# First group's x1 made turned by TensorE, wo turned by VectorE, and a new order at the first group's end

## The chip, the cores and the metric

The kernel runs on one core of one Trainium2 chip. The metric is the device time of one execution in microseconds (us). The median of three runs of the kernel before is 446.29 us (445.64 to 446.54).

## The reference

For 64 sequences of 64 tokens with 512 features, a layer per sequence and causal attention over 16 heads, both added to their input:

```python
# layer 0: each batch b takes one of 200 matrices (64x64) over its tokens
x = x + einsum('bct,bcd->bdt', x, weights[conditions])
# layer 1: attention with 16 heads of 32
q, k, v = heads(x @ Wq.T), heads(x @ Wk.T), heads(x @ Wv.T)
q = q * minimum(attention_precision, 4.0)
scores = where(causal, einsum('bhqd,bhkd->bhqk', q, k) / sqrt(32), min)
out = einsum('bhqk,bhkd->bhqd', softmax(scores), v)
x = x + merge(out) @ Wo.T
```

## The kernel before

**Groups.** The 64 sequences are worked in eight groups of eight (512 tokens). Group g's layer, projections, scores and attention lie in section g; its output projection (o0 to o3) lies in section g + 1. TensorE's program is fully unrolled. VectorE and ScalarE run sections 1 to 6 as a loop of two rounds of three sections (L491, L742), GpSimd (POOL) loops over them one by one.

**The layer.** Each sequence's 64x64 matrix is loaded into `w_sb`, the identity is added (`add_eye`), and TensorE multiplies it with `x_sb` into `score` (`half_layer`, L770; two halves of four sequences). The result, x1, is copied to an x1 buffer `gens[...]`.

**High and low parts.** All projections run as three products of two rounded parts: high times low, low times high, high times high (`product`, L804). ScalarE writes the high part, VectorE the low part. The projections need x1 turned (features on partitions: `x1T`). In later groups VectorE turns blocks of 32x32 (`turn_x1`), 16 transfers on SP put the blocks in place (`move_x1T`), and `x1T_hi`, `x1T_lo` split them. In the first group TensorE turns it instead (`transpose_x1_0`, L794): 16 transposes through an identity, once x1 is copied out of PSUM, two PSUM banks in turn, split by `x1T_high_0` and `x1T_low_0`.

**Weights.** wq, wk and wo are turned by TensorE in the first section (`transpose_weight`, L757, four transposes for each of four column blocks), split by `weight_high` and `weight_low`. wv is turned by VectorE (`turn_wv`), moved by 16 transfers (`move_wv`) and split (`wv_hi`, `wv_lo`).

**Attention.** `scores` (L872) writes scores, VectorE masks them (`mask_scores`) and takes the maxima, POOL subtracts (`shift`), ScalarE takes exp, VectorE sums, POOL normalises, VectorE turns the probabilities (`turn_prob`) into `probT`, four transfers put them in place (`move_prob`), and `attend` (L900) multiplies with V.

**What sets the order.** Every engine's order is written out by hand; each waits in order on semaphores. PSUM has four banks for weights and projections (table `FIRST` for the first section, two banks in turn in `STEADY`), two of them in `av`, and four banks for `score`. A fill waits until its bank's former content is emptied. SP issues its transfers in program order: in the first section x of group 1, four of its eight w matrices, wo, the wv moves, then x of group 2, x1T moves and the first probability moves between them. ScalarE and POOL queues issue some of group 0's w loads, POOL the other four of group 1. In the last step of the first section PE waits for `wo` blocks 2 and 3 to be emptied before `attend`.

## Time and profile before

| | us |
|---|---|
| median of three runs | 446.29 (445.64 to 446.54) |
| profiled execution | 445.32 |
| its span (first to last instruction) | 443.6 |
| TensorE busy | 435.1 (98%) |
| VectorE busy | 282.9 (64%) |
| ScalarE busy | 129.5 (29%) |
| GpSimd busy | 129.9 (29%) |

The profile is of one execution. A busy share of 98% on TensorE means that the other engines' idle time costs nothing in most places; the places to look at are the first stretches of the span, where TensorE waits. Matmuls are pipelined, so rows that follow each other overlap by a little: the distance from start to start is the cost of one, not its duration.

### The profile page before, as it was taken

The page shows a single profiled execution, that of the slowest core. Times are in us where ns is not written, and L with a number is a line of the kernel's source. Part 1 is how long each engine was busy: PE and PEld are TensorE (multiplying, and loading weights), DVE is VectorE, ACT ScalarE, POOL GpSimd, SP SyncE. Part 2 cuts the span into 40 slices and gives each one's busy share as a digit, 9 for nine tenths or more (in the row PEclk, how much of TensorE's full clock was granted, in tenths as well). Part 3 has the DMA queues.
Part 4 walks back from the last instruction along what each step waited for, and adds up shares of the span by engine and source line. Part 5 has one row for each costly group of instructions (what it writes and reads, how often), then busy time and mean ns, then how long its engine had stood idle before and what let it go on. Part 6 is the DMA issues. An engine that isn't in the chain of part 4 may idle for free.

```text
span 443.6 us, 13487 instructions
## 1 busy us (share of the span) xinstructions
PE 435.1 (98%) x5876; PEld 349.7 (79%) x5876; DVE 282.9 (64%) x354; ACT 129.5 (29%) x207; POOL 129.9 (29%) x80
## 2 busy tenths in 40 slices
PE   7899999999999999999999999999999999999997
PEld 6787776888878888788887888788887788888876
DVE  2739995588537865378635885468844686457742
ACT  2327353134132331324113340313413232123300
POOL 3103450165003630056200670017500463015600
PEclk9999999999999999999999999999999999999999
DMA  6964422433233332414324241243320313200242
GB/s 188 313 184 104 110 47 52 105 79 93 84 85 67 94 117 72 100 41 105 106 50 103 61 114 72 49 108 88 105 79 20 80 39 98 74 3 1 73 121 95
DMA packets 40059, 39.70 MB, mean 89 GB/s; under 512 B 9042, under 2 KB 25794, under 8 KB 40002
## 3 DMA queue, kind: packets, MB, share of 16 engines
q1 hardware_dynamic: 39106, 37.90, 32.4%
q8 instruction: 46, 0.75, 0.7%
q10 hardware_dynamic: 672, 0.84, 0.7%
q0 software_dynamic: 224, 0.12, 0.1%
q14 instruction: 11, 0.09, 0.1%
HBM read 13.66 MB, written 8.39 MB: 50 GB/s over the span
## 4 chain that ended last, share of the span: by engine, by line
PE 91%; DVE 3%; POOL 1%; ACT 1%; DMA 1%; ACTq 1%; issue 1%; DVEq 0%
PE work L811 54%; PE work L852 19%; PE score L894 5%; PE av L911 5%; PE score L774 3%; PE av L811 2%; DMA w_sb<-in_L_cond_weights_dram 1%; POOL prob L339 1%; PE work L824 1%; ACT x L372 1%; DVE rowmax L584 1%; DVE turned_x L552 1%; DVE prob L577 1%; POOL prob L334 0%; DVE wvT_l L525 0%
## 5 line engine op out<-in xcount | busy, mean ns | idle before, releaser
L334 POOL TENSOR_TENSOR prob<-prob,rowmax 128x1024 f32<-128x1024 f32 x32 | 61.4, 1920 | 249.2 <-DVE rowmax L584 249.2
L339 POOL TENSOR_TENSOR prob<-prob,rowinv 128x1024 f32<-128x1024 f32 x32 | 62.9, 1965 | 28.6 <-DVE rowinv L590 28.5
L588 DVE TENSOR_REDUCE rowsum<-prob 128x16 f32<-128x1024 f32 x32 | 39.0, 1218 | 22.6 <-ACT prob L418 22.6
L811 PE MATMUL work<-wvT_h,x1T_l 128*128 128x512 f32 x124 | 49.3, 398 | 0.2 <-DVE wvT_l L525 0.2
L577 DVE TENSOR_TENSOR prob<-score,mask 128x1024 f32<-128x1024 f32 x32 | 38.6, 1210 | 16.4 <-PE score L894 16.4
L372 ACT ACTIVATE KT<-work 128x512 f32<-128x512 f32 x30 | 17.9, 598 | 104.6 <-PE work L811 104.0
L811 PE MATMUL work<-wvT_h,x1T_h 128*128 128x512 f32 x124 | 48.4, 390 | 0.0
L811 PE MATMUL work<-wvT_l,x1T_h 128*128 128x512 f32 x124 | 48.3, 390 | 0.0
L811 PE MATMUL work<-x1T_h,wqT_l 128*128 128x512 f32 x116 | 47.5, 410 | 0.3 <-DVE x1T_l L557 0.3
L811 PE MATMUL work<-x1T_h,wkT_l 128*128 128x512 f32 x120 | 47.0, 392 | 0.0
L811 PE MATMUL work<-x1T_l,wkT_h 128*128 128x512 f32 x120 | 46.7, 389 | 0.0
L811 PE MATMUL work<-x1T_h,wkT_h 128*128 128x512 f32 x120 | 46.7, 389 | 0.0
L418 ACT ACTIVATE prob<-prob 128x1024 f32<-128x1024 f32 x32 | 33.9, 1059 | 43.8 <-POOL prob L334 43.8
L811 PE MATMUL work<-x1T_h,wqT_h 128*128 128x512 f32 x116 | 45.4, 391 | 0.0
L811 PE MATMUL work<-x1T_l,wqT_h 128*128 128x512 f32 x116 | 45.3, 390 | 0.0
L852 PE MATMUL work<-woT_h,attnT_l 128*128 128x512 f32 x112 | 43.7, 390 | 0.0
L852 PE MATMUL work<-woT_l,attnT_h 128*128 128x512 f32 x112 | 43.6, 389 | 0.0
L852 PE MATMUL work<-woT_h,attnT_h 128*128 128x512 f32 x112 | 43.6, 389 | 0.0
L565 DVE TENSOR_TENSOR QT<-work,beta 128x512 f32<-128x512 f32 x30 | 20.6, 688 | 35.6 <-PE work L811 35.5
L596 DVE STREAM_TRANSPOSE probT<-prob 128x1024 f32<-128x1024 f32 x32 | 39.2, 1227 | 6.2 <-PE av L911 5.3
L584 DVE TENSOR_REDUCE rowmax<-prob 128x16 f32<-128x1024 f32 x32 | 38.9, 1217 | 0.8
L603 DVE TENSOR_TENSOR attnT_l<-av,attnT_h 128x512 fp32r<-128x512 f32 x28 | 17.8, 675 | 31.9 <-ACT attnT_h L372 31.9
(124 smaller groups left out, 679.4 us busy)
## 6 DMA issues: line engine op xcount, KB each, us to landing
probT<-probT SPq DMA_DIRECT2D x64, 128.0 KB, 2.3
out_dram<-x SPq DMA_DIRECT2D x31, 256.0 KB, 2.0
...
prob<-in_L_cond_Wk_dram SPq DMA_DIRECT2D x2, 512.0 KB, 7.2
x<-in_L_cond_Wv_dram SPq DMA_DIRECT2D x1, 1024.0 KB, 7.2
x<-in_L_cond_Wo_dram SPq DMA_DIRECT2D x1, 1024.0 KB, 6.2
...
```

What stands on the lines that cost most here:

```text
L334: nc.gpsimd.tensor_tensor(prob[:, c], prob[:, c], broadcast(rowmax, c), ALU.subtract).then_inc(shifted, 1)
L339: nc.gpsimd.tensor_tensor(prob[:, c], prob[:, c], broadcast(rowinv, c), ALU.mult).then_inc(normed, 1)
L372: return nc.scalar.activation(o, i, ACT.Copy)
L418: nc.scalar.activation(prob[:, c], prob[:, c], ACT.Exp, scale=INV_SQRT).then_inc(exped, 1)
L577: nc.vector.tensor_tensor(prob[:, c].rearrange("q (r p) k -> q r p k", r=R), score[:, :, n * 256:(n + 1) * 256].rearrange("q r (p k) -> q ...
L584: nc.vector.reduce_max(rowmax[:, c, :], prob[:, c], AX_X).then_inc(maxed, 1)
L588: nc.vector.reduce_sum(rowsum[:, c, :], prob[:, c], AX_X).then_inc(summed, 1)
L596: nc.vector.transpose(probT[:, c % 2, 1:3, :].rearrange("q h (s k) -> q h s k", k=B32), prob[:, c].rearrange("q s (h k) -> q h s k", h=2)) ...
L811: last = nc.tensor.matmul(bank, left[a](c), right[b](c), start=(n == 0), stop=(n == 3 * C - 1))
L852: last = nc.tensor.matmul(bank, a[:, c, p * P:(p + 1) * P], w[:, c, :], start=(c == 0 and a is low), stop=(c == C - 1 and w is wT_h["wo"] ...
L894: last = nc.tensor.matmul(score[b2 * HALF:(b2 + 1) * HALF, r, (c % 2 * PAIRS + p) * S:(c % 2 * PAIRS + p + 1) * S], QT[r * HD:(r + 1) * HD ...
L911: last = nc.tensor.matmul(av[r * HD:(r + 1) * HD, b2, (c % 2 * PAIRS + p) * S:(c % 2 * PAIRS + p + 1) * S], V[b2 * HALF:(b2 + 1) * HALF, p ...
```

## The change

The change does five things. (1) In the first group TensorE no longer transposes x1: `turned_layer_0` multiplies with the operands swapped, so that x1 comes out turned into four PSUM banks (two of `av`, two of `score`), beside `half_layer`, which still makes the untouched x1. Its second half layer comes after q0. Warm-up matmuls before are 5 and 6 instead of 6 and 8, and VectorE's mask copies move back to just before their first use. (2) wo is turned by VectorE into `probT`'s space, moved by 12 transfers of SP and 4 of ScalarE into `gens[2]`, and split into high and low in the second section. (3) The order of loads: wo first, all eight w of group 1 from POOL, six of group 2 from POOL between its steps; `probT` is zeroed later. (4) The end of the first section: v0 waits for wv chunk by chunk, the first probability moves are issued by ScalarE, v3 is copied by ScalarE ahead of x1T's highs, and exp 3 comes after them; VectorE's steps are in a new order. (5) `probT`'s layout has its parts outermost, and the loops of ScalarE and VectorE are unrolled. The diff is cut to its core:

```diff
     FIRST = {"wq0": 0, "wq1": 1, "q0": 0, "wk0": 3, "q1": 2, "wk1": 1, "k0": 0, "wq2": 3, "k1": 2, "wq3": 1, "q2": 0,
-             "wk2": 3, "q3": 2, "wk3": 1, "k2": 0, "k3": 2, "wo0": 3, "v0": 0, "wo1": 1, "v1": 2, "wo2": 3, "v2": 0,
-             "wo3": 2, "v3": 1}
+             "wk2": 3, "q3": 2, "wk3": 1, "k2": 0, "k3": 2, "v0": 0, "v1": 1, "v2": 0, "v3": 1}
...
     W0_SP, W0_ACT, W0_POOL = (2, 4), (0, 1, 6), (3, 5, 7)
-    W1_SP, W1_POOL = (0, 1, 2, 3), (4, 5, 6, 7)
+    W2_SP, W2_POOL = (6, 7), (0, 1, 2, 3, 4, 5)
...
-        probT = sb("probT", [P, 2, 3, SLOTS * B32])
+        probT = sb("probT", [P, 3, 2, SLOTS * B32])
...
+        def x1T_bank_0(p):
+
+            return (av, score)[p // 2][:, p // 2 * 2 + p % 2, :]
...
-        moved_wv = attnT_h[:].bitcast(F32)
+        turned_wo = probT[:, 1:3].rearrange("q h c k -> q (h c k)").rearrange("q (j c b) -> q j c b", c=C, b=B32)
+        turned_w = {"wv": turned_wv, "wo": turned_wo}
+        moved_w = {"wv": attnT_h[:].bitcast(F32), "wo": gens[2][:, :, :]}
...
+        def move_prob_on(engine):
+            for b2 in range(2):
+                q0, q1 = b2 * HALF, b2 * HALF + B32
+                engine.dma_start(probT[q0:q0 + B32, 2], probT[q1:q1 + B32, 1]).then_inc(probT_moved, 16)
+                engine.dma_start(probT[q0:q0 + B32, 0], probT[q0:q0 + B32, 1]).then_inc(probT_moved, 16)
+
+        def move_weight(engine, k, features=range(R)):
+            engine.wait_ge(w_turned[k], C)
+            move_turned(engine, moved_w[k], turned_w[k], w_moved[k], features)
...
                 if sec.first:
                     sp.wait_ge(layer_full, 2)
+                    sp.dma_start(raw["wo"], w_chunks["wo"]).then_inc(raw_loaded["wo"], 16)
                     load_x(1)
-                    load_w(1, W1_SP, [w_loaded] * GB)
-                    sp.dma_start(raw["wo"], w_chunks["wo"]).then_inc(raw_loaded["wo"], 16)
-                    move_wv()
+                    move_weight(sp, "wv")
+                    move_weight(sp, "wo", range(1, R))
+                    move_x1T(1)
 
                     sp.wait_ge(layer_full, 4)
                     load_x(2)
-                    load_w(2, range(1), [w_loaded] * GB)
-                    move_x1T(1, range(R - 1))
-                    move_prob(0, 0)
-                    move_x1T(1, range(R - 1, R))
-                    load_w(2, range(1, GB), [w_loaded] * GB)
+                    load_w(2, W2_SP, [w_loaded] * GB)
...
-            sp.wait_ge(probT_zero, 1)
...
-            nc.gpsimd.memset(probT[:, :, 0, :], 0.0).then_inc(probT_zero, 1)
...
                     shift(g, c + 1)
+                    if isinstance(g, int) and g == 0 and c == 0:
+
+                        pool.wait_ge(layer_full, 4)
+                        for b in W2_POOL[:3]:
+                            load_one_w(pool, 2, b, w2_loaded[b])
                     normalise(g, c)
                     normalise(g, c + 1)
+                    if isinstance(g, int) and g == 0 and c == 0:
+                        for b in W2_POOL[3:]:
+                            load_one_w(pool, 2, b, w2_loaded[b])
 
             pool.wait_ge(layer_full, 2)
-            for b in W1_POOL:
+            for b in range(GB):
                 load_one_w(pool, 1, b, w1_loaded[b])
+
+            nc.gpsimd.memset(probT[:, 0], 0.0).then_inc(probT_zero, 1)
             section(0)
...
-                act.wait_ge(x1_0_full, p + 1)
-                copy(x1T_h[:, :, p * P:(p + 1) * P], av[:, p % 2, :].rearrange("q (c t) -> q c t", c=C)
+                act.wait_ge(x1_0_full, p // 2 + 1)
+                copy(x1T_h[:, :, p * P:(p + 1) * P], x1T_bank_0(p).rearrange("q (c t) -> q c t", c=C)
...
                 weight_high(sec, "wk", 0)
+                x1_copy(0, 0, 2)
                 weight_high(sec, "wk", 1)
                 k_copy(sec, 0)
                 weight_high(sec, "wq", 2)
                 k_copy(sec, 1)
                 weight_high(sec, "wq", 3)
+                move_weight(act, "wo", range(1))
                 weight_high(sec, "wk", 2)
                 for c in range(C):
...
-                weight_high(sec, "wo", 0)
                 v_copy(sec, 0)
-                weight_high(sec, "wo", 1)
                 v_copy(sec, 1)
-                weight_high(sec, "wo", 2)
+                act.wait_ge(probT_zero, 1)
+                act.wait_ge(turned, 2)
+                move_prob_on(act)
+                v_copy(sec, 2)
                 exp(0, 2)
-                v_copy(sec, 2)
-                weight_high(sec, "wo", 3)
+                v_copy(sec, 3)
+                for c in range(C):
+                    x1T_hi(1, c)
                 exp(0, 3)
-                for c in range(C):
-                    x1T_hi(1, c, section_first)
...
                 k_copy(sec, 0)
+                if g == 1:
+                    for c in range(C):
+                        turned_high("wo", c)
                 k_copy(sec, 1)
...
+                    if g == 1:
+
+                        act.wait_ge(w_low["wo"], C)
...
             weight_high(section_first, "wq", 0)
-            x1_copy(0, 0, 0)
             x1T_high_0(0)
             x1T_high_0(1)
-            x1_copy(0, 0, 2)
+            x1_copy(0, 0, 0)
             x1T_high_0(2)
             x1T_high_0(3)
             weight_high(section_first, "wq", 1)
             first_section(section_first)
-            with act.Fori(1, G - GENS, GENS) as g:
-                for i in range(GENS):
-                    section(steady(g + i), (1 + i) % GENS)
+            for g in range(1, G - 1):
+                section(steady(g), g % GENS)
             section(section_last, (G - 1) % GENS)
...
-                    for b in W1_POOL:
+                    for b in range(GB):
                         dve.wait_ge(w1_loaded[b], 16)
-                dve.wait_ge(w_loaded, g * (16 * GB) - 16 * len(W1_POOL))
+                else:
+                    if g == 2:
+                        for b in W2_POOL:
+                            dve.wait_ge(w2_loaded[b], 16)
+                    dve.wait_ge(w_loaded, (g - 2) * (16 * GB) + 16 * len(W2_SP))
...
+                elif c == 0:
+
+                    dve.wait_ge(w_moved["wo"], 16 * R * R)
...
                 q_scale(sec, 0)
-                turn_wv(0)
+                x1_copy_0(3)
+                turn_weight("wv", 0)
                 weight_low(sec, "wk", 0)
-                turn_wv(1)
-                turn_wv(2)
-                turn_wv(3)
+                for c in range(1, C):
+                    turn_weight("wv", c)
                 q_scale(sec, 1)
                 weight_low(sec, "wk", 1)
+                for c in range(C):
+                    turn_weight("wo", c)
                 weight_low(sec, "wq", 2)
                 weight_low(sec, "wq", 3)
+                dve.wait_ge(tri_ready, 1)
+                nc.vector.tensor_copy(mask[0:HALF, :], tri[0:HALF, 0:HALF]).then_inc(mask_ready, 1)
+                nc.vector.tensor_copy(mask[HALF:P, :], tri[HALF:P, HALF:P]).then_inc(mask_ready, 1)
                 add_eye(1)
                 q_scale(sec, 2)
+                dve.wait_ge(mask_ready, 2)
                 mask_scores(0, 0)
                 mask_scores(0, 1)
                 weight_low(sec, "wk", 2)
                 max_rows(0, 0)
                 q_scale(sec, 3)
                 max_rows(0, 1)
-                wv_lo(0)
+                turn_x1(1, 1, 0)
+                turn_x1(1, 1, 1)
                 weight_low(sec, "wk", 3)
-                for p in range(PAIRS):
-                    turn_x1(1, 1, p)
+                turn_x1(1, 1, 2)
+                turn_x1(1, 1, 3)
+                turned_low("wv", 0)
+                sum_rows(0, 0)
                 for c in range(1, C):
-                    wv_lo(c)
-                sum_rows(0, 0)
-                weight_low(sec, "wo", 0)
+                    turned_low("wv", c)
                 sum_rows(0, 1)
                 turn_prob(0, 0)
+                mask_scores(0, 2)
                 turn_prob(0, 1)
-                mask_scores(0, 2)
                 max_rows(0, 2)
-                weight_low(sec, "wo", 1)
                 mask_scores(0, 3)
                 max_rows(0, 3)
-                weight_low(sec, "wo", 2)
                 sum_rows(0, 2)
-                weight_low(sec, "wo", 3)
-                last_v(sec)
                 for c in range(C):
                     x1T_lo(1, c)
                 sum_rows(0, 3)
...
+                if g == 1:
+                    for c in range(C):
+                        turned_low("wo", c)
...
-            dve.wait_ge(tri_ready, 1)
-            nc.vector.tensor_copy(mask[0:HALF, :], tri[0:HALF, 0:HALF]).then_inc(mask_ready, 1)
-            nc.vector.tensor_copy(mask[HALF:P, :], tri[HALF:P, HALF:P]).then_inc(mask_ready, 1)
             dve.wait_ge(eye_ready, 2)
             add_eye_0(0)
             weight_low(section_first, "wq", 0)
             add_eye_0(1)
+            for p in range(PAIRS):
+                x1T_low_0(p)
             x1_copy_0(1)
-            x1T_low_0(0)
...
-            def first_layer_0(a):
+            def turned_layer_0(a):
+
                 pe.wait_ge(w_0_ready, a + 1)
                 pe.wait_ge(x0_loaded[a], 32)
-                half_layer(a)
+                for m in range(2):
+                    for c in range(C):
+                        for h in range(2):
+                            last = nc.tensor.matmul(x1T_bank_0(2 * a + h)[:, c * P + m * HALF:c * P + (m + 1) * HALF],
+                                                    x_sb[h * HALF:(h + 1) * HALF, a, m, c * P:(c + 1) * P],
+                                                    w_sb[h * HALF:(h + 1) * HALF, a, m, :], start=True, stop=True)
+                last.then_inc(x1_0_full, 1)
...
-                        [lambda j: wT_h["wv"][:, j, :], lambda j: wT_l["wv"][:, j, :]])
+                        [lambda j: wT_h["wv"][:, j, :], lambda j: wT_l["wv"][:, j, :]],
+                        (lambda j: pe.wait_ge(w_low["wv"], j + 1)) if sec.first and p == 0 else None)
...
                 first_q(sec, 0)
                 transpose_weight(sec, "wq", 1)
+                transpose_weight(sec, "wk", 0)
                 first_q(sec, 1)
-                transpose_weight(sec, "wk", 0)
+
+                half_layer(1)
...
-                transpose_weight(sec, "wo", 0)
-                pe.wait_ge(wv_low, C)
                 project_v(sec, 0)
                 scores(sec, 1)
-                transpose_weight(sec, "wo", 1)
                 project_v(sec, 1)
-                transpose_weight(sec, "wo", 2)
                 project_v(sec, 2)
-                transpose_weight(sec, "wo", 3)
                 project_v(sec, 3)
-                for f in ("wo2", "wo3"):
-                    pe.wait_ge(emptied[sec.bank(f)], sec.filled(f))
...
+                if g == 1:
+                    pe.wait_ge(w_low["wo"], C)
...
+            warm_up(5)
+            transpose_weight(section_first, "wq", 0)
             warm_up(6)
-            transpose_weight(section_first, "wq", 0)
-            warm_up(8)
-            first_layer_0(0)
-            transpose_x1_0(0)
-            transpose_x1_0(1)
-            first_layer_0(1)
-            transpose_x1_0(2)
-            transpose_x1_0(3)
+            turned_layer_0(0)
+            half_layer(0)
+            turned_layer_0(1)
```

## Rows read from the trace of the kernel before

**Rows 1.** The page: busy line, and TensorE's busy tenths in 40 slices.

```profile
PE 435.1 (98%) x5876; PEld 349.7 (79%) x5876; DVE 282.9 (64%) x354; ACT 129.5 (29%) x207; POOL 129.9 (29%) x80
...
PE   7899999999999999999999999999999999999997
```

**Rows 2.** Windows: stretch, length, busy us (instructions) by engine, PEclk, DMA share, GB/s.

```profile
166.40:218.80 52.40, 52.40 (x749) 42.02 (x729) 33.84 (x42) 15.08 (x24) 15.52 (x8) 1.00 0.33 84
```

**Rows 3.** TensorE's timeline, 0 to 20 us: start, duration, instruction, [idle before, releaser].

```profile
1.66 2.93 PE L996 MATMUL av<-ident 128*128 128x128 f32 x12 [1.66 <-POOL ident L316]
...
5.23 2.67 PE L996 MATMUL av<-ident 128*128 128x128 f32 x16
8.67 1.09 PE L774 MATMUL score<-x_sb,w_sb 64*64 64x512 f32 x8 [0.77 <-DVE w_sb L535]
...
18.66 0.48 PE L811 MATMUL av<-x1T_h,wqT_l 128*128 128x512 f32 x1
```

**Rows 4.** VectorE's timeline, 0 to 12 us.

```profile
7.16 0.91 DVE L724 COPY mask<-tri 64x64 f32<-64x64 f32 x1 [5.12 <-POOL tri L324]
8.10 0.19 DVE L725 COPY mask<-tri 64x64 f32<-64x64 f32 x1
8.32 0.29 DVE L535 TENSOR_TENSOR w_sb<-w_sb,eye 128x128 f32<-128x128 f32 x1
...
10.73 0.29 DVE L535 TENSOR_TENSOR w_sb<-w_sb,eye 128x128 f32<-128x128 f32 x1 [1.51 <-DMA w_sb<-in_L_cond_weights_dram]
```

**Rows 5.** TensorE's timeline, 44 to 62 us.

```profile
44.16 0.60 PE L767 MATMUL av<-ident,x 128*128 128x128 f32 x4
44.97 0.50 PE L811 MATMUL work<-wvT_h,x1T_l 128*128 128x512 f32 x1 [0.21 <-DVE wvT_l L525]
...
49.65 0.66 PE L767 MATMUL work<-ident,x 128*128 128x128 f32 x4
50.06 0.47 PE L811 MATMUL av<-wvT_h,x1T_l 128*128 128x512 f32 x1
...
61.58 0.47 PE L811 MATMUL work<-x1T_h,wqT_l 128*128 128x512 f32 x1 [0.30 <-DVE x1T_l L557]
```

**Rows 6.** The chain that ended last, 37 to 62 us: start, duration, what.

```profile
37.46 2.07 ACT x L372 x4
...
40.74 2.40 DVE turned_x L552 x4
...
44.91 1.14 DVE rowsum L588
...
46.41 1.91 POOL prob L339
```

**Rows 7.** DMA issues in narrow stretches: out<-in, queue, count, KB each, us to landing.

```profile
w_sb<-in_L_cond_weights_dram ACTq DMA_DIRECT2D x1, 16.0 KB, 2.6
...
w_sb<-in_L_cond_weights_dram ACTq DMA_DIRECT2D x1, 16.0 KB, 4.2
...
x<-in_L_cond_Wo_dram SPq DMA_DIRECT2D x1, 1024.0 KB, 6.2
...
prob<-in_L_cond_Wk_dram SPq DMA_DIRECT2D x1, 512.0 KB, 9.4
...
w_sb<-in_L_cond_weights_dram POOLq DMA_DIRECT2D x1, 16.0 KB, 7.0
...
probT<-probT SPq DMA_DIRECT2D x1, 128.0 KB, 2.4
```

**Rows 8.** Timelines of weight loads (8.67 us) and TensorE (31.19 us).

```profile
8.67 0.21 PEld L774 LDWEIGHTS score<-x_sb,w_sb 64*64 64x64 f32 x8 [0.96 <-DVE w_sb L535]
...
31.19 1.83 PE L894 MATMUL score<-KT,QT 32*64 32x64 f32 x128
```

**Rows 9.** Timelines of POOL and SP: one issue, the wv moves.

```profile
15.73 0.52 POOL L200 DMA_DIRECT2D w_sb<-in_L_cond_weights_dram  x1 [0.60 <-issue]
...
22.31 10.64 SPq L227 DMA_DIRECT2D attnT_h<-V  x16
```

99 lines of the change are left out of this document (36 added, 63 removed).

## The prediction

> **What bounds the kernel now.** First the busy line and the forty slices: TensorE is busy for 435.1 of 443.6 us, VectorE for 64%, and only in the first two slices and the last does TensorE fall under 90% [rows 1]. Then the stretches of one group each: from 114 to 376 us lie five of them, and the one shown holds 52.40 us of TensorE work in 52.4, at a granted clock of 1.00, with VectorE at 33.8, ScalarE at 15.1 and GpSimd at 15.5 [rows 2]. So in a steady group nothing but TensorE's own instructions costs time; what the other engines do there is free as long as it keeps its due times. A change can pay only where TensorE idles or where it loses instructions, and this change touches only the first group, from 0 to 61.58 us (where the second group's q0 begins), and some VectorE and ScalarE work in the second.
>
> In the start, TensorE's timeline shows what ends the waits [rows 3]: warm-up matmuls to 7.90, the first half of the layer at 8.67, and q1, the first product with all x1 behind it, at 18.66; between them lie the layer's second half, 16 transposes of x1 and q0. VectorE's timeline gives the releasers: the first `w_sb` add runs at 8.32, straight after two mask copies that waited until 7.16 for GpSimd's `tri`; the second runs at 10.73, behind a transfer [rows 4]. At the end of the first group TensorE stands only shortly [rows 5], but there the chain of waits runs off TensorE, through VectorE and GpSimd [rows 6]: both are nearly equally late, and taking TensorE work away alone would give nothing.
>
> **The start, part by part.** All times are of the profiled execution. (a) Mask copies go behind the first steps, so the first add waits only for its four weights. The last of them is ScalarE's second, issued at 4.46 and 2.6 us on its way, so it is there at 7.06 [rows 7]. Add 0.29: TensorE may start at 7.45, not 8.67. The new warm-ups (10 instructions, 4 transposes, 12 instructions) end near 7.1 at the spacing of [rows 3] (12 in 2.7 us, the later ones about twice as fast), so they cover that. (b) The second add still waits for ScalarE's third load, issued at 6.33 and 4.2 us on its way: 11.02 as before [rows 4, 7]. This is now the anchor. (c) The chain copy of x1, transpose, high, low loses the copy and the transposes. In their place stand two turned layers of 16 matmuls (64x128 weights, 64 columns, two instructions each, 32 in all per half). Their price isn't in the trace. From below: eight 64x64 loads took 0.21 us, 26 ns each [rows 8]; a load of twice the columns at 52 ns, with the two row halves beside each other, gives 32 x 26 = 0.85 us. From above: four transposes with 128-column fp32 weights take 0.36 to 0.41 us, some 0.1 us each at most (49.65 to 50.06 [rows 5]); I take 93 ns, so 32 x 93 = 3.0 us if nothing overlaps. 128 score instructions with 64-column weights in four row groups took 1.83 us, 14 ns each [rows 8], half of 26: loads in other row groups do overlap. So I take 1.4 us a half, near the lower end.
>
> The Trainium skill, TensorE: Matmul & The Clock Gate (LDWEIGHTS, loading the stationary operand), says that a weight load takes its columns divided by 1.2 in ns, whatever its rows, so an estimate by that page is 107 ns a load and 3.4 us a half. The same page, The mechanism, says that loads overlap running matmuls only where the row group differs, which would make it 1.7 us; the score row's 14 ns fits that part.
>
> Sum of the start: turned half 0 from 7.45 to 8.9, layer half 0 to 10.0, turned half 1 from 11.05 to 12.5. ScalarE makes two highs (0.52 each) to 13.7, VectorE the last low to 14.4. q0's first half from 12.5 (1.43), the wq1 and wk0 transposes 0.8, q0's second half from 14.7 to 16.15, layer half 1 to 17.25 (1.09), q1 at 17.35 instead of 18.66: **1.3 us**.
>
> **The wo transposes.** Four sets leave TensorE. Set 0 ends in a wait for `wvT_l`: k3 ends at 44.16, v0 starts at 44.97, 0.81 us; sets 1 to 3 cost about 0.41, 0.36 and 0.36 (49.65 to 50.06 is one) [rows 5]: 1.94 us in all, if v0 finds wv ready. With q1 at 17.35, v0 comes at 42.85. VectorE's own line: scores(0) ends 31.65, two masks (1.14 each) 34.0, wk2 low, max, q3 scale, max to 37.55, two turns, wk3 low at 38.85 (behind ScalarE), two turns to 40.7, wv low 0 to 41.35, the new row sum 0 to 42.8, wv lows 1 to 3 at 43.4, 44.0 and 44.6. v0 now waits chunk by chunk, and needs them at 43.55, 44.2 and 44.9. No stall, but only 0.15 to 0.3 us of margin. Durations are those of the chain [rows 6].
>
> **What comes onto VectorE.** Four wo turns (0.60 each, 2.4 us) stand before the wq2 low, in a stretch where VectorE waited for ScalarE's wq2 high. They need wo loaded. Its issue moves from 21.15 to about 17.4, at SP's head; it took 6.2 us [rows 7], which gives 23.6, turns to 26.05, low at 26.7, and q2 needs it at 26.95. Its cover is 0.25 us; with the other transfers of the start mostly landed by 17 I expect it to be sooner. Four wo lows go off TensorE's banks into the second group, together with four ScalarE highs, where VectorE is busy for 33.8 of 52.4 us [rows 2] and they need 2.5: nothing, as long as they don't push a step that is due, and TensorE's next use of wo is two thirds of a group away.
>
> **What comes onto the queues.** SP loses its four w loads of the second group and moves 16 wv, 12 wo and 16 x1T pieces at 0.665 us each (16 in 10.64) [rows 9]: wv 21.15 to 31.8, landed 34.0, ScalarE's wv highs 34.0 to 36.2; wo to 39.8; x1T from 40.75 to 51.4, landed 53.7, needed at 56.45. ScalarE issues four wo pieces after the wq3 high (27.7 to 30.2) and is due again at 32.0. POOL issues eight w loads of the second group at 1.13 us [rows 9] from 18.5 to 26.9. With 3 to 4 us to land they are in by 30 to 31, and masks need the add only at 31.6; with the 7.0 us that one POOL load took in the crowded start [rows 7] it would be 33.9 and some 2.3 us late. I take the short one: by then the start's loads are through. The memset of probT's zero third comes behind them, long before its first reader. The third group's six w loads stand between POOL's steps: three before normalise 0 (39.8 to 43.3, row sum ready at 42.8), three before shift 2 (48.0 to 51.4, max ready at 51.15). So 0.5 and 0.25 us late, both with more than a microsecond to spare behind them.
>
> **The end of the first group.** v0 to 45.65, scores(1) to 47.55, v1 50.4, v2 53.15, v3 55.9. VectorE: sum 1 46.05, turn 0 47.3, mask 2, turn 1 49.95, max 2 51.15, mask 3, max 3 53.45. ScalarE: v1 copied at 50.95, four probT moves issued to 53.5 (what waits behind them: v2's copy, exp 2 and v3's copy), last landed at 55.3 (2.4 us [rows 7]), attend at 55.95; exp 2 to 55.1; v3 copy to 56.45; x1T high 57.0; VectorE low to 57.7. q0 of the second group starts at 57.85, against 61.58 [rows 5]: **3.7 us**. That is 1.3 of the start, 1.94 of wo, and about 0.4 of attend's wait on `woT_l` and of v3's copy, no longer VectorE's. A chain with five margins below 0.5 us doesn't keep them all: I take off 0.3. Turned probabilities 2 and 3 now come behind x1T's lows and one more row sum wait, some 0.2 us later after q0 than before; the moves behind them must land before attend(0,1), 11.1 us after q0, so this is a sixth thin margin.
>
> **The unrolled loops** of VectorE and ScalarE change nothing: TensorE has no gap at any edge of the loop, in the stretch shown or the other four [rows 2]. The probT layout changes neither bytes nor count of moves. Taken both ways, from a gain to a loss, I give them 0.3 us.
>
> **Rivals.** (1) The turned layers are bound by unshared weight loads. At 3.0 us a half, half 0 with its layer ends at 11.5, half 1 at 14.5, q0's second half starts at 16.75, q1 at 19.3: 2.0 us later than forecast, gain 1.4, 444.9 us. For it: 128-column loads, never seen in halves. Against it: 14 ns per score load. 12%. (2) Covers that break: the wo load or the eight POOL loads land late. q2 stalls by (landing time from issue - 6.45) us, as the wq2 low stands behind the wo turns; POOL loads delay the masks as said. 1 to 2.3 us together, gain 1.1 to 2.4: 443.9 to 445.2. For it: both went through a full DMA stretch before, 7.0 and 9.4 us [rows 7]. Against: less is in flight now. 19%. (3) **Slower**: the same in-order block on VectorE at its worst. If the wo load takes as long as the second half of Wk did, 9.4 us, the stall is 2.95 us and the change is worth 0.5 (same). From 10.8 us it eats 4.3, and the kernel ends above 447.2. No row is that long. 4%, and 7% for the middle. (4) It doesn't do what it says: the group's end stays where VectorE and GpSimd put it, at 61.5, since the wait is only shifted. For that the sums, masks and turns would have to be as late as before; but they start 1.4 us sooner and lose five steps of 0.6 us (four wo lows, V3's copy). It falls under the 7%.
>
> **How the numbers follow.** Profiled execution: 445.32 us, span 443.6. Less 3.4 gives a span of 440.2 and 441.9 us. The median shown is 446.29, 0.97 above that execution; less 3.4 it is 442.9. With some of the margin I took off likely unused, I say **442.8**. Forecast (gain 2.8 to 4.2): 58%. Rivals 1 and 2: 31%. Within 0.2%, 7%. Slower by over 0.2%, 4%. The range reaches from a gain of 4.6 (turned layers at 0.85 us and no margin lost) to one of 1.0: 441.7 to 445.3. Since 0.2% is about what a measurement of this kernel can tell from no change, faster 0.89, same 0.07, slower 0.04.
>
> **What would show it.** The first turned layer near 7.5 us and 1.4 us long, q1 near 17.4; the wq2 low before 26.9; the new add before 31.6; v0 near 42.9 without idle time; q0 of the second group near 57.9; steady stretches still of 52.4. I am wrong if a turned half takes 3 us, if TensorE idles before q2, the second layer or v0, if attend waits for ScalarE's moves, or if TensorE isn't at its full clock from 7.5 on after the shorter warm-up.

## The result: slower by about 1%, and the profile after

| | median us (lowest to highest) | profiled execution | span | granted clock over the span |
|---|---|---|---|---|
| before | 445.52 (444.74 to 446.54), 20 executions | 445.32 | 443.6 | 1.000 |
| after | 451.25 (444.45 to 455.05), 20 executions | 449.66 | 448.0 | 0.992 |

The ratio is 1.0089 (95%: 1.0069 to 1.0109); it leaves out executions far above a kernel's fastest, and between the medians it is 1.013. The forecast was 442.8; it was taken off 446.29, the median of three executions, which lies 0.8 above the median of 20. How the times of one program go with the clock is plain from the 20 executions: 444.45 us at a granted clock of 1.000 (one), 450.74 on average at 0.992 (ten), 454.84 at 0.981 (two).

The page of the kernel after (answers to [rows 1]), with the clock's line and the chain by engine:

```profile
span 448.0 us, 13348 instructions
PE 435.9 (97%) x5902; PEld 351.1 (78%) x5902; DVE 286.0 (64%) x357; ACT 129.6 (29%) x208; POOL 135.0 (30%) x90
...
PE   6899879999999999999999999999999999999997
...
PEclk9899998999999999999999999999999999999999
...
PE 88%; DMA 4%; DVE 3%; issue 2%; ACTq 1%; POOLq 1%; POOL 0%; ACT 0%; DVEq 0%
```

The loss lies in slices 1 to 6, and the granted clock has two dents. TensorE's timeline of the start (answers to [rows 3]; start, duration, instruction, [idle before, releaser]):

```profile
4.81 1.64 PE L1007 MATMUL av<-ident 128*128 128x128 f32 x12
8.04 2.00 PE L802 MATMUL av<-w_sb,x_sb 64*128 64x64 f32 x32 [1.59 <-DVE w_sb L552]
9.97 1.09 PE L790 MATMUL score<-x_sb,w_sb 64*64 64x512 f32 x8
12.79 2.00 PE L802 MATMUL score<-w_sb,x_sb 64*128 64x64 f32 x32 [1.73 <-DVE w_sb L552]
...
21.24 0.50 PE L824 MATMUL av<-x1T_h,wqT_l 128*128 128x512 f32 x1
```

A turned half costs 1.93 us from start to start, and q1 starts at 21.24, later than the 18.66 of before. The first row is the last part of the warm-up. Its twelve instructions follow each other at 0.21 us for a while and at 0.11 us behind that, and the place where the spacing changes is not fixed: 6.7 us in the kernel before, 5.1 here. Two of the experiments below have the same 26 instructions ahead of the layer (e10 first, then e3):

```profile
4.81 2.77 PE L996 MATMUL av<-ident 128*128 128x128 f32 x12
```

```profile
4.69 1.50 PE L1006 MATMUL av<-ident 128*128 128x128 f32 x12
```

So the warm-up ends anywhere from 6.20 (e3) to 7.58 us (e10), 6.45 here, and with it the idle stretch ahead of the layer grows or shrinks. The profile's granted clock reads 1.00 at both spacings this early. Windows of TensorE (stretch, length, busy us, PEclk, DMA share, GB/s):

```profile
6.00:8.00 2.00, 0.45 (x4) 1.00 0.75 205
8.00:10.00 2.00, 1.96 (x36) 1.00 0.52 128
10.00:12.00 2.00, 1.06 (x10) 1.00 0.86 291
12.00:14.00 2.00, 1.21 (x22) 1.00 1.05 408
...
15.00:16.00 1.00, 1.00 (x8) 0.66 1.05 387
16.00:18.00 2.00, 2.00 (x11) 0.50 0.83 299
18.00:19.00 1.00, 1.00 (x8) 0.64 0.15 53
...
66.00:67.00 1.00, 1.00 (x48) 0.76 0.06 16
67.00:69.00 2.00, 2.00 (x6) 0.50 0.00 0
69.00:70.00 1.00, 1.00 (x4) 0.53 0.00 0
...
171.00:223.00 52.00, 52.00 (x719) 1.00 0.32 83
```

Twice the granted clock goes to 0.50 (1.2 GHz) for about 3.4 us, 1.7 us lost each time, though TensorE is then fully busy; ahead of each lie idle stretches (1.59 and 1.73 us; 2.43 us). Behind 70 us the clock stays at 1.00, and a steady stretch is busy as in [rows 2]. The releasers of the start are in VectorE's timeline (answers to [rows 4]), ScalarE's queue and SP's queue:

```profile
7.70 0.29 DVE L552 TENSOR_TENSOR w_sb<-w_sb,eye 128x128 f32<-128x128 f32 x1 [5.64 <-DMA w_sb<-in_L_cond_weights_dram]
...
12.44 0.29 DVE L552 TENSOR_TENSOR w_sb<-w_sb,eye 128x128 f32<-128x128 f32 x1 [3.81 <-DMA w_sb<-in_L_cond_weights_dram]
```

```profile
3.51 1.75 ACTq L205 DMA_DIRECT2D w_sb<-in_L_cond_weights_dram  x2
...
6.74 0.53 ACTq L205 DMA_DIRECT2D w_sb<-in_L_cond_weights_dram  x1
```

```profile
6.51 0.42 SPq L270 DMA_DIRECT2D prob<-in_L_cond_Wq_dram  x1
```

ScalarE's third w load is now issued at 6.74, behind SP's large Wq load at 6.51; before it was 6.33 [rows 7], ahead of it. It takes 5.51 us to land (4.2 before), and the second add comes at 12.44 instead of 10.73. At the first group's end (answers to [rows 5]), TensorE, VectorE and GpSimd:

```profile
39.73 2.15 PE L790 MATMUL score<-x_sb,w_sb 64*64 64x512 f32 x16 [0.71 <-DVE prob L594]
...
50.92 0.50 PE L824 MATMUL work<-wvT_h,x1T_l 128*128 128x512 f32 x1 [1.34 <-DVE wvT_l L543]
...
64.98 1.47 PE L925 MATMUL av<-probT,V 64*32 64x64 f32 x128 [2.43 <-DMA probT<-probT]
66.38 0.69 PE L824 MATMUL work<-x1T_h,wqT_l 128*128 128x512 f32 x1
```

```profile
36.30 0.43 DVE L564 TENSOR_TENSOR w_sb<-w_sb,eye 128x256 f32<-128x256 f32 x1 [3.46 <-DMA w_sb<-in_L_cond_weights_dram]
...
47.94 3.53 DVE L543 TENSOR_TENSOR wvT_l<-attnT_h,wvT_h 128x512 fp32r<-128x512 f32 x3
...
63.73 3.74 DVE L578 TENSOR_TENSOR x1T_l<-x1T,x1T_h 128x512 fp32r<-128x512 f32 x4 [0.59 <-ACT x1T_h L387]
```

```profile
48.10 2.21 POOL L344 TENSOR_TENSOR prob<-prob,rowinv 128x1024 f32<-128x1024 f32 x1 [0.93 <-DVE rowinv L607]
...
63.22 1.90 POOL L344 TENSOR_TENSOR prob<-prob,rowinv 128x1024 f32<-128x1024 f32 x1 [1.03 <-DVE rowinv L607]
```

And two pieces of the chain of waits (start, duration, what), the last w load of the second group and the last probability move:

```profile
31.04 5.14 DMA w_sb<-in_L_cond_weights_dram
...
59.38 5.46 DMA probT<-probT
```

**Where the time went, against the forecast** (profiled execution, at q0 of the second group, 57.85 forecast). Start to q1: turned halves 2 x (1.93 - 1.4) = 1.1, second add 12.44 - 11.02 = 1.4, clock 1.7, together 4.2; 3.9 seen (21.24 - 17.35). Middle: the wait ahead of the second group's layer for masks that wait for its late w loads, and that layer's own slower 2.15 us, 1.1. wv's low pieces 1.3. Attend's wait for ScalarE's moves 2.4, less 0.2 for smaller differences. Sum 8.5: 66.38 (the 0.2 is what is left over, and no row was read for it). Then 1.7 of clock: 10.2 in all. Behind that the kernel wins back 2.4 us against the forecast, 1.2 of it in one stretch that is told of below; the other 1.2 is not explained. That leaves 7.8, and 440.2 + 7.8 = 448.0.

### The profile page after: what moved, and what is told of

The parts are those of the page before. It is cut to its first block, busy times and chain, and to the rows that moved or that the text cites. A ratio compares the mean times of both kernels' runs of the same rounds, so it can differ in the third digit from the quotient of the medians.

```text
span 448.0 us, 13348 instructions
## 1 busy us (share of the span) xinstructions
PE 435.9 (97%) x5902; PEld 351.1 (78%) x5902; DVE 286.0 (64%) x357; ACT 129.6 (29%) x208; POOL 135.0 (30%) x90
## 3 DMA queue, kind: packets, MB, share of 16 engines
q10 hardware_dynamic: 1440, 1.62, 1.5%
## 4 chain that ended last, share of the span: by engine, by line
PE 88%; DMA 4%; DVE 3%; issue 2%; ACTq 1%; POOLq 1%; POOL 0%; ACT 0%; DVEq 0%
PE work L824 54%; PE work L866 19%; PE score L908 5%; PE av L925 5%; PE score L790 3%; DMA w_sb<-in_L_cond_weights_dram 2%; DMA probT<-probT 1%; PE work L837 1%; DVE wvT_l L543 1%; POOLq L204 1%; DVE turned_x L573 1%; DVE prob L594 1%; DVE rowmax L601 1%; PE score L802 0%; PE score L881 0%
## 5 line engine op out<-in xcount | busy, mean ns | idle before, releaser
L824 PE MATMUL work<-wvT_h,x1T_l 128*128 128x512 f32 x128 | 51.0, 398 | 1.3 <-DVE wvT_l L543 1.3
L824 PE MATMUL work<-wvT_h,x1T_h 128*128 128x512 f32 x128 | 49.9, 390 | 0.0
L824 PE MATMUL work<-wvT_l,x1T_h 128*128 128x512 f32 x128 | 49.9, 390 | 0.0
L387 ACT ACTIVATE V<-work 128x512 f32<-128x512 f32 x32 | 19.1, 597 | 62.5 <-PE work L824 62.5
```

The costliest lines, as they stand in the source:

```text
L387: return nc.scalar.activation(o, i, ACT.Copy)
L824: last = nc.tensor.matmul(bank, left[a](c), right[b](c), start=(n == 0), stop=(n == 3 * C - 1))
```

## The experiments

Medians and ratios are against executions of the kernel before on the same chip (medians of 445.2 to 445.5). "Full clock" counts the executions whose granted clock was 0.999 or 1.000; "longest idle" is TensorE's longest idle stretch in the profile, behind 4 us. Of each kernel one execution was profiled, so the place of a fall of the clock is known for that one alone. The kernel before ran beside the experiments in 108 executions; 100 of them were at full clock, and its own longest idle stretch is 0.77 us by the profile's count.

| run | median us | ratio (95%) | full clock | longest idle us |
|---|---|---|---|---|
| after | 451.25 | 1.0089 (1.0069 to 1.0109) | 1 of 20 | 2.43 |
| e1_fill | 448.29 | 1.0074 (1.0048 to 1.0101) | 4 of 6 | 3.27 |
| e2_x2_late | 449.11 | 1.0073 (1.0050 to 1.0097) | 1 of 6 | 1.89 |
| e4_old_start | 452.17 | 1.0155 (1.0122 to 1.0188) | 0 of 6 | 3.19 |
| e5_new_start_only | 452.10 | 1.0146 (1.0127 to 1.0165) | 0 of 4 | 5.69 |
| e7_unroll_only | 445.49 | 1.0012 (1.0000 to 1.0024) | 10 of 11 | 0.80 |
| e6_bulk_behind | 449.39 | 1.0088 (1.0053 to 1.0123) | 0 of 6 | 2.09 |
| e3_sum_late, e14_sum_timed | 442.74 (one), 447.53 | 1.0031 (1.0004 to 1.0058) | 1 of 1, 2 of 12 | 1.53, 1.62 |
| e8_mended | 446.44 | 1.0021 (1.0003 to 1.0039) | 10 of 12 | 1.90 |
| e9_more_warm | 452.75 | 1.0139 (1.0102 to 1.0176) | 1 of 6 | 3.76 |
| e10_before_short_warm | 444.23 | 0.9979 (0.9961 to 0.9997) | 4 of 10 | 1.31 |
| e11_sum_warm | 447.74 | 1.0036 (1.0011 to 1.0061) | 4 of 12 | 1.67 |
| e12_best | 445.90 | 1.0021 (0.9994 to 1.0048) | 8 of 12 | 1.87 |
| e13_both_ends | 446.28 | 1.0011 (0.9984 to 1.0038) | 8 of 12 | 2.14 |
| e15_start_only | 450.72 | 1.0133 (1.0093 to 1.0173) | 0 of 6 | 2.75 |
| e16_ten_more | 444.68 | 0.9969 (0.9951 to 0.9988) | 12 of 12 | 0.83 |
| e17_ten_more_x2 | 443.70 | 0.9954 (0.9937 to 0.9971) | 11 of 11 | 0.64 |

### One part at a time

**e1, fillers at the start** (of the kernel after); `fill(n)` issues n matmuls of `ident` into a free bank of `work`:

```diff
-            warm_up(6)
+            warm_up(12)
             turned_layer_0(0)
             half_layer(0)
+            fill(8)
             turned_layer_0(1)
```

> The changed kernel with 6 more warm-up matmuls ahead of the first turned layer and 8 between the first half layer and the second turned layer (written to a free bank); nothing else. Clock theory: TensorE's idle 1.6 us before 8.04 and 1.7 us before 12.8 let the granted clock fall to 0.50 from 15.3 to 18.6, which cost some 1.6 us; filled, the clock stays at 1.00 there, q1 starts near 19.6 instead of 21.24 and the kernel is 1.5 to 2 us faster than the changed one (about 449.3). Rival, that the late w transfers alone set the start: the clock may stay up, but q1 stays within 0.5 us of 21.2 because VectorE's lows end it, and the time stays near 451.

No idle stretch is left before 38 us, the clock stays at 1.0 in the profile, and the median falls by 3.0 us. The later waits stay (1.34 at wv, 3.27 at attend), and in this profile the clock does not fall behind them: an idle stretch of 3.27 us does not always bring a fall.

**e2, SP's x loads late**:

```diff
                     sp.wait_ge(layer_full, 4)
+                    sp.wait_ge(probT_moved, 64)
                     load_x(2)
```

> The changed kernel, but SP loads x and w of the third group only after the first four probability moves have landed. Transfer theory: the moves on ScalarE's queue took 5.5 us to land because x of the third group and the x1T moves were under way; now they take 2.3 to 3 us, attend's wait shrinks from 2.43 to under 0.5 us, and the clock doesn't fall at 66.5; about 3.5 us faster than the changed kernel, near 447.5. Rival, that ScalarE issues them too late and VectorE's chain is late anyway: the wait stays above 1.5 us and the time near 451.

Attend no longer waits, and each move lands 2.4 us after its issue, so those loads were the cause. But q0 then waits 1.72 us for x1T's low pieces, which take 3.72 us beside GpSimd. The median is 1.6 us above the 447.5 of the theory; in the profiled execution the clock was at 0.50 from 8.5 to 22 us, behind 1.89 us of idle time ahead of the first layer.

**e4, the old start in the kernel after**: layer, transposes and copies of x1 as before, with warm-ups of 6 and 8; the rest is the kernel after.

```diff
-            turned_layer_0(0)
-            half_layer(0)
-            turned_layer_0(1)
+            first_layer_0(0)
+            transpose_x1_0(0)
+            transpose_x1_0(1)
+            first_layer_0(1)
+            transpose_x1_0(2)
+            transpose_x1_0(3)
```

> The changed kernel with the start of the kernel before (x1 copied, then transposed by TensorE, 6 and 8 warm-ups, early mask copies, both half layers ahead of q0). If the turned start with its idle stretches is the loss: q1 near 18.7, loads of the second group 5 us earlier, the new add no longer late, and 3 to 5 us faster than the changed kernel (446 to 448), below 445.5 only if the wo part is a gain by itself. If the loss lies in the end of the first group: attend still waits over 2 us and the time stays above 449.

Without the turned layers it is no faster: 452.17, over 4 us above the expected 446 to 448. The add still comes at 12.64, since the order of the loads is that of the kernel after (third w at 6.73). So putting the old layers back takes nothing off the loss.

**e5, the new start in the kernel before**: turned layers and warm-ups of 5 and 6 alone (e4's diff the other way round); wo, loads and end as before.

> The kernel before with the turned start alone (turned layers, 5 and 6 warm-ups, late mask copies, second half layer behind q0). Clock and load theory: the clock falls to half once near 15 us in most runs and q1 starts 1.5 to 2.5 us later than 18.66, so it is 1 to 3 us slower than the kernel before (446.5 to 448.5). The prediction's own step, that the start gains 1.3 us, would give 444.2.

Here the third w load is issued at 6.33, the second add comes at 10.55, and q1 at about 17.8: with the order of the loads kept, the start gains 0.9 us of the forecast 1.3. The warm-up ends at 7.57 here, TensorE idles 0.20 and 0.10 us ahead of the two turned halves, and the clock stays at 1.00 through the start. The gain is given back in a wait of 5.69 us for `wkT_l`, as SP's later loads and wv's moves now stand behind the later second half layer; the kernel before's order does not fit this start. The median of 452.10 is 3.6 us above the upper end of what was expected.

**e7, only the loops unrolled** in the kernel before:

```diff
-            with act.Fori(1, G - GENS, GENS) as g:
-                for i in range(GENS):
-                    section(steady(g + i), (1 + i) % GENS)
+            for g in range(1, G - 1):
+                section(steady(g), g % GENS)
```

> The kernel before with nothing changed but the loops of VectorE and ScalarE unrolled. In the changed kernel ScalarE's first index load came 0.3 us later, SP's 0.3 us earlier, and ScalarE's third w load, now issued behind SP's first bulk load (6.74 against 6.51), took 5.5 us instead of 4.2. Unrolling theory: the other program text shifts ScalarE by some 0.04 us at 2.1 us and turns this race, so here too the third w load goes at 6.7, the second add runs near 12.4 instead of 10.73, and the kernel is 1 to 2 us slower than before (447). Rival, that another part of the change turns it: add at 10.7 and 445.4, the same as before.

445.49: nothing, as the prediction had it.

**e6, SP's large loads behind its first w pieces**:

```diff
+            sp.wait_ge(w0_loaded[1], 16)
             sp.dma_start(raw["wq"][:, 1], w_chunks["wq"][:, 1]).then_inc(wq_loaded[1], 16)
```

> The changed kernel with one wait more: SP's bulk loads of the weights wait until ScalarE's second w load has landed (about 7.1), so that ScalarE's third is issued ahead of them. Race theory: the third w load takes about 4.2 us or less, the second add runs near 11.0 instead of 12.44, TensorE's idle time before the second turned layer falls under 0.5 us, the clock stays at 1.00 around 15 us, q1 starts near 18 instead of 21.2, and the kernel is 2 to 4 us faster than the changed one (447 to 449), less what attend's wait takes back. Rival, that the share of the DMA engines at 8 to 12 us is the cause whatever the order: add still near 12.3, no gain.

The second add comes at 10.79 instead of 12.44, so ScalarE's third load had been late behind SP's large ones. The idle stretch ahead of the second turned layer is gone, but 0.91 us ahead of the first remains, and the granted clock was under 0.999 in all six executions. In the profiled one it falls behind that stretch and stays low for ten microseconds, and q1 comes at 22.80 and not at 18:

```profile
8.24 2.00 PE L803 MATMUL av<-w_sb,x_sb 64*128 64x64 f32 x32 [0.91 <-DVE w_sb L553]
```

```profile
10.00:11.00 1.00, 1.00 (x14) 0.67 1.11 338
11.00:20.00 9.00, 9.00 (x61) 0.50 0.71 264
```

**e3 and e14, the first row sum behind wv's low pieces** (one kernel under two names):

```diff
-                turned_low("wv", 0)
-                sum_rows(0, 0)
-                for c in range(1, C):
+                for c in range(C):
                     turned_low("wv", c)
+                sum_rows(0, 0)
                 sum_rows(0, 1)
```

> The changed kernel with row sum 0 behind all four wv lows, as in the kernel before. In the changed one two of three wv lows took 1.2 to 2.3 us while POOL normalised, and v0 waited 1.34 us. Contention theory (VectorE's low has both operands in SBUF and is held up while POOL's operation runs): the three lows take about 0.6 us each again, 1.85 together against 3.53, and v0 waits under 0.3 us. Rival, that the lows are slow because of their place or the moves under way: they stay at 3.5 us for three.

> The changed kernel with the first row sum behind wv's low pieces, nothing else; this was looked at once, at 442.74 us with the granted clock at 1.0 throughout. If the start with its idle stretches is what lowers the clock, most runs show 0.98 to 0.996 and the median is 1 to 2 us under the changed kernel's, 449.5 to 450; if it was wv's wait that brought the loss, most runs show 1.0 and the median is 442.7 to 444.

VectorE's timeline, e14:

```profile
47.71 2.45 DVE L543 TENSOR_TENSOR wvT_l<-attnT_h,wvT_h 128x512 fp32r<-128x512 f32 x4
```

Ahead of GpSimd's normalisation the four pieces take 0.61 us each and the wait at wv is gone; beside it three took 3.53. This is worth 3.7 us of the median, the most of any single edit, and more than the 1.34 us of the wait (attend's wait is 1.46 in this profile too, instead of 2.43); the median is 2 us under what the first theory gave. The one execution of e3 was at full clock, and its third w load was issued at 6.97, ahead of SP's at 7.26 (add at 11.31, q1 at 18.5): 442.74. That this is the time forecast for the change is luck: its q0 of the second group starts at 60.94 and not at 57.85, what follows is 2.2 us shorter than the forecast had it, and the forecast was counted from a base 0.8 us too high. In e14's profile it was 6.75 behind 6.51, the add came at 12.61, and the clock was at 0.50 from 9 to 19 us. One program, both orders, in one profile each: what decides it, the profiles do not show.

### Is it the warm-up?

**e9**, the kernel after; **e10**, the kernel before; **e11**, e9 with e14's late row sum.

```diff
-            warm_up(6)
+            warm_up(12)
```

```diff
-            warm_up(6)
+            warm_up(5)
             transpose_weight(section_first, "wq", 0)
-            warm_up(8)
+            warm_up(6)
```

> The changed kernel with the twelve warm-up multiplications of the part of six back in place (5 and 12 instead of 5 and 6), nothing else. Theory A (the cut warm-up left TensorE idle for 1.59 us ahead of the first turned layer, and that with the 1.73 us ahead of the second made the granted clock fall to 0.50 at 15.3 to 19 us): with the first gap under 0.5 us the windows from 8 to 20 us stay at 1.0, the first q0 runs at 0.12 us an instruction throughout, and the time falls by 1.2 to 1.8 us, to about 449.7. Theory B (the second addition at 12.4 us, behind ScalarE's third w load, is what counts, and 1.7 us of idle time ahead of the second turned layer is enough by itself for the fall): the clock still falls to 0.5 after 12.8 us and the time stays within 0.5 us of 451.2. Both leave the wait of 1.3 us at wv's first pieces and of about 2.4 us ahead of attend.

> The kernel before with its warm-up multiplications cut from 6 and 8 to 5 and 6, as the change cuts them, nothing else. Theory A (a shorter warm-up alone lowers the granted clock later): a stretch of 1 to 4 us at 0.5 appears before 20 us and the time rises by 0.5 to 2 us, to 446 to 447.5. Theory B (the warm-up matters only with the waits that the turned layers bring): 445.2 to 445.8, clock 1.0 in all windows from 8 us on.

> The changed kernel with the warm-ups at 5 and 12 and the first probability row sum put behind all four of wv's low subtractions in VectorE's order, so that these run before GpSimd's normalisation begins. Theory: the 1.34 us wait of TensorE for wv's turned pieces goes (subtractions end 3 to 4 us earlier), so 1.0 to 1.4 us less than the same kernel with only the warm-ups, some 448.3. Rival (the time is held at the end of the first group by ScalarE's probability moves, landing 5.4 us after issue, whatever TensorE does before): the wait ahead of attend grows by what the other shrinks, and the gain is under 0.5 us.

e10's windows of TensorE:

```profile
10.00:11.00 1.00, 0.30 (x3) 1.00 0.62 229
11.00:12.00 1.00, 0.58 (x4) 0.50 1.01 387
12.00:20.00 8.00, 7.19 (x32) 0.50 1.07 333
20.00:21.00 1.00, 1.00 (x7) 0.50 1.07 201
```

In the kernel before, the idle time ahead of the layer is 1.31 us with the cut and 0.77 without (the warm-up ends 0.32 us earlier, the add comes 0.22 later), and in 6 of 10 executions the clock falls, in the profiled one for ten microseconds. So far theory A holds. But e9, with that stretch closed and 1.58 us left ahead of the second turned layer, is not better than the kernel after, and theory A's number is missed by 3 us; in its profile the clock falls at 13.0, as the 1.58 us end, and once more behind 3.76 us at attend. So either stretch can bring a fall. e11 adds nothing to the row sum (447.74 and 447.53).

e10 is also faster than before in spite of the clock, which neither theory had. Between the second attend and the third it needs 39.8 us, the kernel before 41.1. In the kernel before stands there:

```profile
74.06 1.93 PE L774 MATMUL score<-x_sb,w_sb 64*64 64x512 f32 x11
76.14 1.08 PE L774 MATMUL score<-x_sb,w_sb 64*64 64x512 f32 x5
```

This layer takes 3.09 us to the next product, the later ones 1.88: 1.2 us more, and nothing that the profile names releases its 12th matmul. e7, with as many matrix instructions, has 0.7 us more at the same layer; e10, with six fewer, has none. What the rest of e10's gain is stays open. At full clock its four executions took 443.01, 443.26, 443.04 and 443.72.

### Mending it together

**e8** (kernel after: 12 warm-ups, 8 fillers, e6's wait, second half layer ahead of q0's second half, late row sum, and SP instead of ScalarE issuing the probability moves, behind x1T's). **e12**: the same with 3 fillers, and ScalarE issuing them. **e13**: e12 with e2's wait and x1T's low pieces ahead of the third row sum. **e15**: only e12's warm-ups, fillers and wait. e12's edits are e1's diff (with 3), e6's, e14's and this; e13 adds e2's and the second block:

```diff
+                pe.wait_ge(x1T_low, 4)
+                half_layer(1)
                 first_q(sec, 1)
-                half_layer(1)
...
-                sum_rows(0, 2)
                 for c in range(C):
                     x1T_lo(1, c)
+                sum_rows(0, 2)
                 sum_rows(0, 3)
```

> The changed kernel with every suspected cost taken away at once: warm-ups 5, 12 and 8 as fillers, SP's bulk loads behind ScalarE's second w load, the second half layer ahead of q0's second half (second group's loads 1.4 us earlier), row sum 0 behind the wv lows, and SP issuing the first probability moves behind x1T's and ahead of the third group's x. If these five are the whole loss, the clock stays at 1.00, q1 starts near 18.1, v0 near 43.9 without a wait, and the second group's q0 starts near 60: 1 to 2.5 us faster than the kernel before (443 to 444.5). If VectorE's and POOL's chain holds the end as the fourth rival had it, q0 of the second group stays near 61.6 and the time near 445.4.

> The changed kernel with five edits: warm-ups 5 and 12, three filler multiplications behind the first half of the layer, SyncE's bulk w loads behind the landing of its first pieces (so that ScalarE's third load isn't behind them), the second half layer ahead of q0's second half, and the first row sum behind wv's low subtractions. ScalarE keeps the probability moves. If the losses found so far add up (start 1.7 + clock 1.6, late second group of loads 0.7, wv 1.3 us), the second addition is at 10.6 to 11.0, q1 starts at 18 to 18.5, no wait is left at wv, attend starts at 58 to 59 and the time is 443 to 444.5, a ratio to before of 0.995 to 0.998. If instead the probability moves of ScalarE, beside SyncE's x load of the third group, hold the end, attend waits 2 us or more and the time is 445 to 446.5.

> The kernel with the five edits (warm-ups 5 and 12, three fillers, bulk w loads behind w's first pieces, second half layer ahead of q0's second half, first row sum behind wv's low pieces), and two more at the end of the first group: SyncE's x loads of the third group wait until the four probability moves of ScalarE have landed, and VectorE takes x1T's low pieces ahead of the third row sum, so that GpSimd's third normalisation is behind them. Theory (ScalarE's moves are late because SyncE's x loads share the DMA engines with them, and the low pieces are slow because GpSimd runs beside them): attend's wait of 1.40 us shrinks to under 0.3, the four low pieces take 2.5 us instead of 3.75, and the time is 1.3 to 2 us under the 445.9 of the five edits, so 444.2 (443.6 to 444.8). Rival (the third group's layer then waits for its own loads, as SyncE issues them 3 us later): TensorE waits at 74 us and the time stays at 445.5 to 446.5.

> The changed kernel with the start alone mended: warm-ups 5 and 12, three fillers between the first half layer and the second turned one, SyncE's bulk w loads behind its first pieces. Everything from the first group's middle on is the changed kernel's. If the start's idle stretches account for the clock and for the 1.7 us of the late second addition: 8 of 10 runs at 0.999 or 1.0, q1 at 19.5 or earlier, 447 to 448. If the clock falls behind the waits of 1.3 and 2.4 us at the first group's end as well, half of the runs are under 0.998 and the time is 449 to 450.

In e8, SP comes to the moves only at 56.68 and attend waits 1.90: another queue was no way out. q0 of the second group starts at 62.89, and 446.44 is above both numbers. In e12 the add comes at 10.72, q1 at 19.3, wv is not waited for, and attend waits 1.40; its 445.90 is above the 443 to 444.5 that the sum of the losses gave. In e13 attend's wait is 0.26 and the low pieces take 2.50 us instead of 3.75, as expected, but both row sums and GpSimd's normalisation then stand ahead of QT's first copy, and TensorE waits 1.28 us for that at 66.2: no gain, by a third way that neither theory named. e15, at 450.72, missed the 447 to 448 of its theory by 3 us; the 449 to 450 of the other case is nearer. Its profile, and those of e12 and e13, show TensorE's timeline near the end like this (e12):

```profile
416.49 1.43 PE L925 MATMUL av<-probT,V 64*32 64x64 f32 x123
419.80 0.31 PE L925 MATMUL av<-probT,V 64*32 64x64 f32 x5 [1.87 <-issue]
```

Inside one attend, behind the 123rd of 128 instructions, TensorE stands for 1.87 us (2.14 and 2.12 in the others, at the same instruction) and nothing releases it. In e15 the clock is low just behind it (423 to 428 us, windows at 0.66). e5, with 5918 matrix instructions, has 2.05 us inside the same attend, behind the 124th instruction, and the clock is low behind it too. e9 and e11, with 5914, have 1.56 and 1.62 us inside the last output projection instead; the kernel after has neither.

**e16**: e12 and ten instructions more, in attend's wait. **e17**: e16 with e2's wait.

```diff
+                for _ in range(5):
+                    nc.tensor.matmul(av[:, 0, 0:P], ident[:, :], ident[:, :], start=True, stop=True)
                 attend(0, 0, lambda p: pe.wait_ge(emptied[sec.bank(f"v{p}")], sec.filled(f"v{p}")))
```

> The kernel with the five edits, and ten more matrix instructions (five filler multiplications) ahead of the first attend, where TensorE idles 1.40 us for ScalarE's probability moves; 5930 instead of 5920 in all. Theory (the idle stretch of 1.87 us inside the last group's first attend comes with the place of the instructions in the program, as it sits at the same instruction in the three kernels with 5920): it is gone from there, and no idle stretch over 1 us stands after 75 us, as in the kernel with eight fillers, which has 5930 too; the ten instructions lie in the wait; the time is 443.5 to 444.3, 1.6 to 2.4 us under the five edits' 445.9. Rival (the stretch belongs to a late probability move or another wait of the last group, and the trace does not name it): it stays at the same instruction, and the time is 445.5 to 446.3.

> As ten_more, and SyncE's x loads of the third group wait until ScalarE's four probability moves have landed. The moves then land about 2.4 us after issue and attend is ready 1.1 us earlier, but q0's first product needs x1T's low pieces, 3.7 us long beside GpSimd's normalisation: I expect attend's wait under 0.4, the wait ahead of q0 at 1.0 to 1.5 (0.41 in the five edits), and a time within 0.5 us of ten_more. If the low pieces do not hold it, it is 1 us or more below.

The stretch at the end is gone in both (a smaller one, 0.83 us, stands at 63.6 in e16), every execution runs at full clock, and both kernels beat the one before: 444.68 (0.4 above my upper end) and 443.70 against 445.44. That e17 is 1.0 better than e16 was outside what I expected; e16's two stretches at 60.8 and 63.6 are 1.55 us together, e17 has 0.64. But little of what they gain is won where the change works. q0 of the second group starts at 61.41 in e17 and at 61.58 in the kernel before, 0.2 us apart; the other 1.6 us of the 1.8 between the spans (441.8 against 443.6) lie behind it. And e10, which has none of the change, took 443.0 to 443.7 at full clock, as e17 does. e17's page and TensorE's timeline:

```profile
PE 436.9 (99%) x5930; PEld 353.0 (80%) x5930; DVE 284.4 (64%) x357; ACT 129.3 (29%) x208; POOL 134.6 (30%) x90
...
PEclk9999999999999999999999999999999999999999
```

```profile
58.01 1.27 PE L966 MATMUL av<-ident 128*128 128x128 f32 x10
59.22 1.56 PE L926 MATMUL av<-probT,V 64*32 64x64 f32 x128
61.41 0.47 PE L825 MATMUL work<-x1T_h,wqT_l 128*128 128x512 f32 x1 [0.64 <-DVE x1T_l L580]
```

## Why the prediction was wrong

It said 442.8 and faster with 0.89; the kernel is slower, outside the range. Point by point:

- **First add and warm-ups.** "TensorE may start at 7.45 ... end near 7.1, so they cover that": the add came at 7.70, near enough, but the warm-ups ended at 6.45. The last 12 took 1.64 us, where I had made 2.3 of the spacing in [rows 3]: I had taken its change at 6.7 us for a fixed place, and it came at 5.1. The same instructions took from 1.50 (e3) to 2.77 us (e5, e10), so no single number was right. That left 1.59 us idle, and e10 shows that 1.31 us alone can be followed by a fall of the clock. The text named the clock after a shorter warm-up under "What would show it" and gave it no price; this is the first step that failed.
- **Second add "11.02 as before".** It failed: 12.44. I kept the old issue time for a load whose queue I had not changed; it was issued 0.4 us later, and SP's first large load 0.3 us earlier, ahead of it. Why both moved stays open (not by the unrolled loops alone: e7). e6 and e3 show what order does: 10.79 and 11.31.
- **Turned half 1.4 us.** The mechanism was right, the size off: 1.93, inside the bounds; 1.1 us for two. Rival 1's 3.0 is excluded for these layers. The 60 ns of one instruction are four times the 14 ns of a score load that I leaned on [rows 8], and twice the 26 ns of a 64-column load. The Trainium skill, TensorE: Matmul & The Clock Gate (The mechanism), with loads that overlap where the row group differs, gave an estimate of 1.7 us; the trace is 0.2 us above that.
- **Wo's transposes gone, wo turns ahead of wq2's low.** Right: q2 does not wait, even with turns at 27.43, since all behind had moved too. wo took 6.0 us to land, and the wq2 low ended 0.4 us ahead of q2.
- **The eight POOL loads "in by 30 to 31".** Failed: last landing 36.2. They wait for the second half layer, which ended at 21.3 and not 17.3, and that is 4 us; the rest is their time to land, put at 3 to 4 us and 5.1 to 7.5 in the trace. The masks came late and TensorE waited 0.71 us.
- **wv's low pieces "43.4, 44.0 and 44.6" with 0.15 to 0.3 us of margin.** Failed through a term that was missing: 0.6 us is their duration only while GpSimd is not in a normalisation, and the new order puts the first row sum, which starts it, between piece 0 and piece 1. The three took 3.53 us, the third ready 1.7 us late. e14 shows it. The Trainium skill, SBUF — State Buffer (Who interferes with whom), says that a VectorE instruction with two SBUF inputs contends with a GpSimd instruction that reads SBUF, and that the one issued second is held until the first ends. The trace agrees: GpSimd's 48.10 to 50.31 covers 2.2 of the 3.53 us, and reading both operands of these subtractions in the code would have priced it.
- **ScalarE's moves, 2.4 us to land.** Failed: 5.46 us beside SP's x loads, attend waited 2.43. I took the landing time of a queue that was alone in its stretch. e2 and e13 show that the x loads are the cause.
- **q0 of the second group 3.7 us earlier.** It was 4.8 later, and behind it the clock fell once more for 1.7 us. The two falls of the clock (3.4 us), the waits named above and the size of the turned halves make up the difference. Without a fall the kernel after took 444.45 in its one execution at full clock, 1.1 below before's 445.52, and e14's two took 443.85 and 443.95. That is still no proof that the change saves time by itself: the kernel before has the 1.2 us stretch at 75 us, the kernel after has not, and e10, without the change, took 443.0 to 443.7 at full clock. The earliest q0 of the second group in any run was at 60.48 (e13), 1.1 us ahead of before's 61.58, against the 3.7 of the forecast; how much of that is the change's own, no run shows.
- **Unrolled loops, nothing.** Right (e7).
- **The rivals.** The fourth, that end and start stay put, and the third, slower by VectorE's in-order block behind wo's load, did not occur. The second came nearest, with the w loads late, at 0.7 us. None had the clock in it, and none the slower side by way of several small stretches, with a loss by the clock on top.

What stays open: why the same length of idle time is followed by a fall in one place and not in another (0.91 us in e6's profile is, 3.27 us in e1's is not); why the first loads come in another order; and what stands behind the unreleased stretches.
